# Dynamic filter of a spectral layer: the nine taps of a position laid side by side in SBUF, and ScalarE's work of a chunk ordered for three table loads

## The chip, the cores and the metric

One core of a Trainium2 chip runs the whole program in one launch. The metric is the device time of a launch in microseconds (us). The engines are TensorE (PE; its weight loads are PEld), VectorE (DVE), ScalarE (ACT), GpSimd (POOL) and SyncE (SP). TensorE's clock has two levels, 1.2 and 2.4 GHz; the profile shows the granted clock as a share of the full one, so 0.50 is 1.2 GHz.

## The reference, cut to what matters

The program computes a gated scan layer, a 2D spectrum, a dynamic filter of that spectrum, the inverse spectrum and a feed-forward layer. The change touches the dynamic filter alone. For 8 images, 64 channels and a spectrum of 256 rows by 129 columns (131 with the border):

```python
fgn_in = jnp.concatenate([mag, phase], axis=1)
h = jax.nn.gelu(conv2d(fgn_in, fgn1_w, fgn1_b, 'SAME', groups=C), approximate=False)   # 3x3, 64 channels
filters = conv2d(h, fgn2_w, fgn2_b, 'VALID')             # 1x1, 2 * 64 channels * 9 taps
mag_f, phase_f = jnp.split(filters, 2, axis=1)
mag_f = softmax over the nine taps; phase_f = softmax over the nine taps
fm = sum over taps of unfold_3x3(mag) * mag_f            # fp: the same with phase
fc = fm * cos(fp) + i * fm * sin(fp)
```

## The kernel before, in words

Six stages run one after the other; each is a block in which every engine follows its own instruction stream and waits on semaphores. The dynamic filter (`dynamic_filter`) works on the spectrum as a flat array: 8 images of 20 chunks (`N` = 160), a chunk of 10 tiles (`TILES`), a tile of 168 positions (`TILE`). The 128 partitions are 64 channels of magnitude and 64 of phase. Tiles alternate between two buffers (`t` = 0 or 1) of the logits in PSUM (`ps_logit`, three banks, three taps of 168 columns in each), of the exponentials (`terms`) and of the products (`products`). The loop goes by steps of two tiles, so tile 7 of a chunk is step 3 with `t` = 1.

For tile T the engines do this, in the order in which their streams are written:

- PE (L1011 to L1034): the logits of tile T+1 (`weigh`, L1016, nine matmuls, recorded as 18), once the exponentials of tile T-1 have freed that PSUM buffer; then three matmuls that subtract the maximum of tile T from its logits (L1026); then five or four taps of a convolution six steps ahead (`convolve`, L1007, 20 or 16 records).
- DVE (L1175 to L1191): the maximum over taps of tile T+1 (`find_max`, L1172, reads PSUM); exponentials times the 3x3 window, for tile T (L1186); the sum of the exponentials over taps (L1190, reads `terms`, where the nine values of a position lie 168 floats apart).
- ACT (L1059 to L1072): the exponentials of tile T from PSUM (L1063); a copy of the plane's window into PSUM for DVE (L1069); after an odd tile, two copies of the convolution's result into `hidden` (L1051).
- POOL (L1120 to L1134): the sum of the nine products as four adds of 672, 336, 168 and 168 elements (L1126, L1128, L1130, L1133).

A function written by hand, `between(n, tile)`, puts the end of the chunk before into the stream of the present one after the named tile: the logarithm and reciprocal of the weight sums on ACT (L1080, L1083, tile 1), the division on POOL (L1144, L1146, tiles 2 and 3), the clamp of the phase on DVE (L1197, tile 4), its absolute value and a copy on ACT (L1087, L1088, tile 5), the sine on ACT (L1093, tile 7), and two products on POOL (L1150, L1152, tiles 8 and 9). A second, `after`, puts gelu on ACT behind tile 3 (L1057): the last 672 positions of this chunk and the first 1008 of the next. ACT holds one table set at a time; gelu and the sine each need another set than the exponential and logarithm, so there are four loads in a chunk: before gelu, after gelu, before the sine, after the sine. SP loads the plane of a chunk three ahead and stores the result (L969, L977), both once per chunk.

## Time and profile before

| | us |
|---|---|
| median of 3 runs | 21034.83 |
| lowest and highest | 21032.3, 21045.36 |
| the profiled execution, its own time | 21044.92 |
| its span | 21043.1 |
| PE busy, of the span | 17608.9 (84%) |
| DVE busy | 15597.5 (74%) |
| ACT busy | 11882.1 (56%) |
| POOL busy | 9704.4 (46%) |

Busy shares of the whole span mix six stages. In the profile's 40 slices DVE stands at nine tenths or more from slice 14 to slice 32, which is the dynamic filter, and lower nearly everywhere else but at the beginning. Matmuls are pipelined and their ends are modelled, so a busy PE is not PE at its peak, and a few of their records can be missing.

### The profile page before, as it was taken

How to read it: one execution, taken by the hardware profiler on the slowest of the kernel's cores; microseconds unless marked ns; L12 is line 12 of the kernel's file. 1: busy time of each engine (PE TensorE's matmuls, PEld its weight loads, DVE VectorE, ACT ScalarE, POOL GpSimd, SP SyncE). 2: the span in 40 equal slices, each digit the busy share in tenths (PEclk: the TensorE clock that was granted, in tenths of full speed). 3: DMA queues.
4: the chain of work that ended last, by engine and by line, in shares of the span. 5: the costliest groups of instructions: out<-in, count | busy, mean ns of one | idle time of the engine just before them, and what ended most of it. 6: DMA issues, size and time to landing. Idle time of an engine off the chain costs nothing. (4 is left out here: it accounts for less than half of the span.)

```text
span 21043.1 us, 315281 instructions
## 1 busy us (share of the span) xinstructions
PE 17608.9 (84%) x107478; PEld 12840.6 (61%) x107478; DVE 15597.5 (74%) x13587; ACT 11882.1 (56%) x14272; POOL 9704.4 (46%) x8332
## 2 busy tenths in 40 slices
PE   1777768888887888888888888888888889999998
PEld 0333337777776666666666666666666679973333
DVE  7888864444446999999999999999999932224444
ACT  1777765455554555555555555555555532237776
POOL 0555541111113666666666666666666610002222
PEclk9999989999998898998888898888888989999999
DMA  7444433333332111111111111111111135544444
GB/s 277 159 158 160 157 128 81 79 81 79 77 81 46 31 31 29 29 29 29 29 29 30 32 30 29 29 29 29 29 29 30 31 109 149 151 159 184 181 185 169
DMA packets 986354, 1796.95 MB, mean 85 GB/s; under 512 B 47889, under 2 KB 837009, under 8 KB 878674
## 3 DMA queue, kind: packets, MB, share of 16 engines
q1 hardware_dynamic: 528722, 1109.94, 17.4%
q10 hardware_dynamic: 456704, 674.29, 10.7%
q8 instruction: 624, 10.22, 0.2%
q14 instruction: 304, 2.49, 0.0%
HBM read 970.85 MB, written 813.21 MB: 85 GB/s over the span
## 5 line engine op out<-in xcount | busy, mean ns | idle before, releaser
L1016 PE MATMUL df_ps_logit<-df_hidden,df_filter_w 65*128 (+1 forms) x28800 | 4889.1, 328 | 945.1 <-ACT df_terms L1063 813.2
L1016 PEld LDWEIGHTS df_ps_logit<-df_hidden,df_filter_w 65*128 65x128 f32 x28800 | 4445.3, 202 | 1441.8 <-issue 1438.2
L1190 DVE TENSOR_REDUCE df_sums<-df_terms 128x1512 f32 (+1 forms) x1600 | 4834.3, 3021 | 0.0
L1063 ACT ACTIVATE df_terms<-df_ps_logit 128x1512 f32<-128x1512 f32 x1600 | 2290.6, 1432 | 4002.8 <-PE df_ps_logit L1026 3960.5
L1126 POOL TENSOR_TENSOR df_partial<-df_products 128x672 f32<-128x672 f32 x1600 | 2592.9, 1621 | 2785.7 <-DVE df_products L1186 2781.4
L1007 PE MATMUL df_ps_conv<-df_plane,df_conv_w 128*64 128x168 f32 x28800 | 2815.4, 347 | 59.9 <-DMA df_plane<-polar_scratch 56.9
L1186 DVE TENSOR_TENSOR df_products<-df_terms,df_ps_window 128x1512 f32<-128x1512 f32 x1600 | 2755.8, 1722 | 146.2 <-ACT df_ps_window L1069 97.0
L1172 DVE TENSOR_REDUCE df_largest<-df_ps_logit 128x168 bf16<-128x1512 f32 x1600 | 2760.6, 1725 | 82.3 <-PE df_ps_logit L1016 77.3
L1007 PEld LDWEIGHTS df_ps_conv<-df_plane,df_conv_w 128*64 128x64 f32 x28800 | 2177.6, 156 | 1007.1 <-issue 888.9
L832 DVE COPY fs_mirrored<-fs_by_col 128x256 f32<-128x256 f32 x1024 | 719.0, 748 | 2026.9 <-ACT fs_by_col L744 2025.3
L1460 POOL TENSOR_TENSOR ff_x<-ff_y,ff_x 128x512 f32<-128x512 f32 x512 | 644.8, 1270 | 3369.8 <-DMA ff_x<-image_scratch 1838.3
L1026 PE MATMUL df_ps_logit<-df_largest,df_neg_identity 128*128 128x504 bf16 x4800 | 1562.6, 441 | 494.1 <-DVE df_largest L1172 491.5
L718 PE MATMUL fs_ps_spec<-fs_forward,fs_by_col 128*128 128x258 f32 x4096 | 1163.5, 434 | 474.9 <-issue 438.2
L1128 POOL TENSOR_TENSOR df_partial<-df_partial 128x336 f32<-128x336 f32 x1600 | 1440.8, 900 | 125.4
L718 PEld LDWEIGHTS fs_ps_spec<-fs_forward,fs_by_col 128*128 128x128 f32 x4096 | 866.9, 216 | 686.3 <-issue 488.8
L812 POOL TENSOR_TENSOR fs_work_a<-fs_work_a,fs_work_b 128x2064 f32<-128x2064 f32 x64 | 290.6, 4541 | 1850.6 <-ACT fs_work_b L760 1850.6
L1133 POOL TENSOR_TENSOR df_sums<-df_partial,df_products 128x168 f32 (+1 forms) x1600 | 952.9, 596 | 300.9 <-POOL df_partial L1130 295.1
L463 POOL TENSOR_TENSOR sc_y<-sc_x,sc_down 128x1024 f32<-128x1024 f32 x256 | 726.7, 2860 | 726.4 <-DVE sc_down L553 726.4
L1026 PEld LDWEIGHTS df_ps_logit<-df_largest,df_neg_identity 128*128 128x128 bf16 x4800 | 461.1, 108 | 967.2 <-DVE df_largest L1172 655.3
L718 PE MATMUL fs_ps_spec<-fs_forward,fs_mirrored 128*128 128x258 f32 x4096 | 1044.6, 400 | 0.0
L356 PE MATMUL sc_ps_upd<-sc_x,sc_w_fold 128*128 128x512 f32 x1024 | 634.0, 726 | 477.6 <-DVE sc_across L529 477.6
L704 PE MATMUL fs_ps_col<-fs_forward,fs_x 128*128 128x258 f32 x4096 | 976.2, 380 | 49.3 <-DMA fs_x<-xn_scratch 49.3
(171 smaller groups left out, 29501.8 us busy)
## 6 DMA issues: line engine op xcount, KB each, us to landing
df_plane<-polar_scratch SPq DMA_DIRECT2D x320, 486.0 KB, 6.0
filtered_scratch<-df_turned SPq DMA_DIRECT2D x320, 420.0 KB, 4.5
st_x<-in_x SPq DMA_DIRECT2D x64, 2048.0 KB, 7.3
sc_x<-in_x SPq DMA_DIRECT2D x128, 1024.0 KB, 4.8
y_scratch<-sc_y ACTq DMA_DIRECT2D x128, 1024.0 KB, 3.9
xn_scratch<-sc_xn ACTq DMA_DIRECT2D x128, 1024.0 KB, 3.9
fs_x<-xn_scratch SPq DMA_DIRECT2D x256, 512.0 KB, 4.6
image_scratch<-is_image ACTq DMA_DIRECT2D x256, 512.0 KB, 3.5
```

The lines of the kernel that those rows point to most:

```text
L704: ins = pe.matmul(ps_col[c % 2][:, wt, 0:2 * KW], x_in[c // LOAD][:, t, c % LOAD, wt * P:wt * P + P], forward[:, t, 0, :], start=(t == 0), ...
L718: ins = pe.matmul(ps_spec[c % 2][:, kt, 0:2 * KW], left, forward[:, wt, 0 if ri == 0 else 1 + kt, :], start=(wt == 0 and ri == 0), stop=(w ...
L1007: ins = pe.matmul(ps_conv[half * C:half * C + C, 0:TILE], conv_w[:, tap, :], plane[:, window:window + TILE], start=(tap == 0), stop=(tap = ...
L1016: ins = pe.matmul(ps_logit[t][:, tap // 3, tap % 3 * TILE:tap % 3 * TILE + TILE], filter_w[:, tap, :], hidden[:, bass.ds(n % 2 * CHUNK + a ...
L1026: ins = pe.matmul(ps_logit[t][:, b, 0:T3], neg_identity[:, :], largest[t][:, :].unsqueeze(1).to_broadcast([P, 3, TILE]), start=False, stop ...
L1063: act.activation(terms[t][:, :, :].rearrange("p (b c) q -> p b (c q)", b=3), logits(t), ACT.Exp).then_inc(exped, 1)
L1126: pool.tensor_tensor(partial[:, :, :], p[:, 0:4, :], p[:, 4:8, :], ALU.add).then_inc(sum_step, 1)
L1128: pool.tensor_tensor(partial[:, 0:2, :], partial[:, 0:2, :], partial[:, 2:4, :], ALU.add).then_inc(sum_step, 1)
L1133: pool.tensor_tensor(sums[:, 1, bass.ds(n % 2 * CHUNK + at(it, t), TILE)], partial[:, 0, :], p[:, 8, :], ALU.add).then_inc(sum_done, 1)
L1172: dve.tensor_reduce(largest[t][:, :], logits(t).rearrange("p b (c q) -> p q b c", q=TILE), AX.XY, ALU.max).then_inc(max_done, 1)
L1186: dve.tensor_tensor(products[t][:, :, :].rearrange("p (a b) q -> p a b q", a=3), w[:, :, :].rearrange("p (a b) q -> p a b q", a=3), window ...
L1190: dve.tensor_reduce(sums[:, 0, bass.ds(n % 2 * CHUNK + at(it, t), TILE)], w[:, :, :].rearrange("p k q -> p q k"), AX.X, ALU.add).then_inc( ...
```

## The change

`terms`, `products` and `partial` are laid out with the taps innermost: the nine values of a position are adjacent. ACT therefore reads the logits from PSUM in steps of 168 columns and writes SBUF without gaps; DVE's two SBUF reads and its write run without gaps, and it reads the window in PSUM in runs of three; POOL's four adds read runs of four, runs of two, and single elements out of every nine or four. Gelu of a whole next chunk (1680 positions) stands behind tile 7 (step 3), in front of the sine, and the tables are loaded for gelu, for the sine and for the exponential again: three loads. The logarithm and the reciprocal are cut in halves of 840 positions and spread over tiles 1 and 2; the divisions move to tiles 3 and 4, the clamp to tile 5, copy and absolute value to tile 6; both last products stand at tile 9.

```diff
-        terms = [m.sb(f"df_terms{t}", [P, TAPS, TILE]) for t in range(2)]
-        products = [m.sb(f"df_products{t}", [P, TAPS, TILE]) for t in range(2)]
-        partial = m.sb("df_partial", [P, 4, TILE])
+        terms = [m.sb(f"df_terms{t}", [P, TILE, TAPS]) for t in range(2)]
+        products = [m.sb(f"df_products{t}", [P, TILE, TAPS]) for t in range(2)]
+        partial = m.sb("df_partial", [P, TILE, 4])
-        logits = lambda t: ps_logit[t][:, :, 0:T3]
+        by_position = lambda t: ps_logit[t][:, :, 0:T3].rearrange("p b (c q) -> p q b c", q=TILE)
...
-                    pe.wait_ge(activated, n * 2 + (1 + (it >= LEAD)))
+                    pe.wait_ge(activated, n + 1)
...
-                    act.activation(terms[t][:, :, :].rearrange("p (b c) q -> p b (c q)", b=3), logits(t),
+                    act.activation(terms[t][:, :, :].rearrange("p q (b c) -> p q b c", b=3), by_position(t),
                                    ACT.Exp).then_inc(exped, 1)
...
                     if tile == 1:
-                        w = sums[:, 0, bass.ds(base, CHUNK)]
                         act.wait_ge(weight_summed, n * TILES + (TILES + 2))
-                        act.activation(w, w, ACT.Ln).then_inc(log_taken, 1)
-                        act.wait_ge(log_taken, n + 1)
                         act.sem_inc(log_seen, 1)
-                        act.activation(w, w, ACT.Exp, scale=-1.0).then_inc(inverted, 1)
-                    elif tile == 5:
+                        logarithm(0)
+                    elif tile == 2:
+                        logarithm(1)
+                        invert(0)
+                        invert(1)
+                    elif tile == 6:
                         act.wait_ge(filtered, n + 1)
-                        act.activation(turned[0:C, :], turned[C:P, :], ACT.Abs).then_inc(quarter_step, 1)
+                        act.sem_inc(log_seen, 1)
                         act.activation(sums[C:P, 1, bass.ds(base, CHUNK)], sums[0:C, 1, bass.ds(base, CHUNK)],
                                        ACT.Copy).then_inc(trig_done, 1)
+                        act.activation(turned[0:C, :], turned[C:P, :], ACT.Abs).then_inc(quarter_step, 1)
                     elif tile == 7:
...
-                    if it == LEAD - 2:
-                        ahead = LEAD if left else 0
-                        act.wait_ge(conv_copied, n * STEPS * 2 + ((STEPS + ahead) * 2 + 2))
-                        act.sem_inc(conv_seen, 1)
-                        activate(n, LEAD, STEPS)
+                    if it == STEPS - 2:
                         if left:
-                            activate(n + 1, 0, LEAD)
-                        act.preload_act_table_set("natural_log_exp_and_others")
+                            act.wait_ge(conv_copied, n * STEPS * 2 + (2 * STEPS * 2 + 2))
+                            act.sem_inc(conv_seen, 1)
+                            activate(n + 1)
+                            if first:
+                                act.preload_act_table_set("natural_log_exp_and_others")
...
-                    pool.tensor_tensor(partial[:, :, :], p[:, 0:4, :], p[:, 4:8, :], ALU.add).then_inc(sum_step, 1)
+                    pool.tensor_tensor(partial[:, :, :], p[:, :, 0:4], p[:, :, 4:8], ALU.add).then_inc(sum_step, 1)
...
-                    pool.tensor_tensor(partial[:, 0:2, :], partial[:, 0:2, :], partial[:, 2:4, :], ALU.add).then_inc(sum_step, 1)
+                    pool.tensor_tensor(partial[:, :, 0:2], partial[:, :, 0:2], partial[:, :, 2:4], ALU.add).then_inc(sum_step, 1)
...
-                    pool.tensor_tensor(partial[:, 0, :], partial[:, 0, :], partial[:, 1, :], ALU.add).then_inc(sum_step, 1)
+                    pool.tensor_tensor(partial[:, :, 0], partial[:, :, 0], partial[:, :, 1], ALU.add).then_inc(sum_step, 1)
...
-                    pool.tensor_tensor(sums[:, 1, bass.ds(n % 2 * CHUNK + at(it, t), TILE)], partial[:, 0, :],
-                                       p[:, 8, :], ALU.add).then_inc(sum_done, 1)
+                    pool.tensor_tensor(sums[:, 1, bass.ds(n % 2 * CHUNK + at(it, t), TILE)], partial[:, :, 0],
+                                       p[:, :, 8], ALU.add).then_inc(sum_done, 1)
...
-                                     ap=[list(first.ap[0]), [EDGE, 3], [1, 3], [1, TILE]])
+                                     ap=[list(first.ap[0]), [1, TILE], [EDGE, 3], [1, 3]])
...
-                                      w[:, :, :].rearrange("p k q -> p q k"), AX.X, ALU.add).then_inc(weight_summed, 1)
+                                      w[:, :, :], AX.X, ALU.add).then_inc(weight_summed, 1)
...
-                    if tile == 4:
+                    if tile == 5:
                         dve.wait_ge(stored, n * 32 + 16)
-                        dve.wait_ge(divided, n + 2)
+                        dve.wait_ge(divided, n * 2 + 3)
```

On PE only the number that `weigh` waits for is new: one gelu per chunk in place of two.

## Rows read from the trace of the kernel before

**Rows 1.** Windows: busy time of each engine, granted TensorE clock, DMA.

```profile
core 0: us, PE busy (x) PEld busy (x) DVE busy (x) ACT busy (x) POOL busy (x), PEclk, DMA share, GB/s
8000.00:15000.00 7000.00, 6035.84 (x42124) 4740.35 (x42122) 6873.15 (x3349) 4105.54 (x4428) 4782.38 (x4753) 0.89 0.13 30
9939.00:9955.00 16.00, 14.64 (x66) 11.07 (x66) 12.56 (x7) 4.75 (x6) 11.00 (x10) 0.50 0.33 75
10117.00:10123.00 6.00, 4.73 (x24) 2.84 (x25) 5.97 (x4) 4.61 (x4) 2.79 (x3) 0.50 0.01 3
```

**Rows 2.** Groups by line, 8000 to 15000 us (busy us, mean ns, idle before).

```profile
L1190 DVE TENSOR_REDUCE df_sums<-df_terms 128x1512 f32 x1081 | 3266.6, 3022 | 0.0
...
L1087 ACT ACTIVATE df_turned<-df_turned 64x1680 f32<-64x1680 f32 x108 | 172.6, 1598 | 107.4 <-DVE df_turned L1197 107.4
...
L1197 DVE TENSOR_SCALAR df_turned<-df_sums 64x1680 f32 x108 | 131.6, 1218 | 3.4
```

**Rows 3.** Tile `df_terms`: its exponentials (ns min/median/max, first and last start).

```profile
L1063 ACT ACTIVATE df_terms<-df_ps_logit x1600: 1431/1431/1437, 6593.4 to 16958.8; 128x1512 f32<-128x1512 f32 x178
```

**Rows 4.** Timeline, TensorE and ScalarE, full clock (start us, length us, engine).

```profile
10019.48 2.83 PE L1016 MATMUL df_ps_logit<-df_hidden,df_filter_w 65*128 x18
...
10022.14 0.80 PE L1026 MATMUL df_ps_logit<-df_largest,df_neg_identity 128*128 128x504 bf16 x3
...
10022.88 1.36 PE L1007 MATMUL df_ps_conv<-df_plane,df_conv_w 128*64 128x168 f32 x16
10023.04 1.43 ACT L1063 ACTIVATE df_terms<-df_ps_logit 128x1512 f32<-128x1512 f32 x1 [3.08 <-PE df_ps_logit L1026]
...
10024.61 2.83 PE L1016 MATMUL df_ps_logit<-df_hidden,df_filter_w 65*128 x18 [0.38 <-ACT df_terms L1063]
```

**Rows 5.** Timeline, VectorE: one tile.

```profile
10026.81 1.72 DVE L1186 TENSOR_TENSOR df_products<-df_terms,df_ps_window 128x1512 f32<-128x1512 f32 x1
...
10028.45 3.03 DVE L1190 TENSOR_REDUCE df_sums<-df_terms 128x1512 f32 x1
...
10031.39 1.72 DVE L1172 TENSOR_REDUCE df_largest<-df_ps_logit 128x168 bf16<-128x1512 f32 x1
```

**Rows 6.** Timeline, GpSimd: first sum of a tile, next work.

```profile
10034.83 1.62 POOL L1126 TENSOR_TENSOR df_partial<-df_products 128x672 f32<-128x672 f32 x1 [2.29 <-DVE df_products L1186]
...
10038.73 1.97 POOL L1144 TENSOR_TENSOR df_sums<-df_sums  x1
```

**Rows 7.** Timeline, ScalarE: the tile with the sine.

```profile
10062.64 1.43 ACT L1063 ACTIVATE df_terms<-df_ps_logit 128x1512 f32<-128x1512 f32 x1 [3.88 <-PE df_ps_logit L1026]
...
10063.96 0.60 ACT L1069 ACTIVATE df_ps_window<-df_plane 128x510 f32<-128x510 f32 x1
...
10065.31 1.28 ACT L1093 ACT_TABLE_LOAD   x1
...
10066.60 1.79 ACT L1093 ACTIVATE df_turned<-df_turned,df_quarter 128x1680 f32<-128x1680 f32 x1
...
10069.70 1.43 ACT L1063 ACTIVATE df_terms<-df_ps_logit 128x1512 f32<-128x1512 f32 x1
```

**Rows 8.** Timeline, TensorE: logits at low clock, and after a gap.

```profile
10005.56 5.41 PE L1016 MATMUL df_ps_logit<-df_hidden,df_filter_w 65*128 x18
...
10014.34 2.83 PE L1016 MATMUL df_ps_logit<-df_hidden,df_filter_w 65*128 x18
...
10071.33 4.74 PE L1016 MATMUL df_ps_logit<-df_hidden,df_filter_w 65*128 x18 [2.08 <-ACT df_terms L1063]
```

**Rows 9.** Groups by line, whole run: stepped and contiguous operands.

```profile
L463 POOL TENSOR_TENSOR sc_y<-sc_x,sc_down 128x1024 f32<-128x1024 f32 x256 | 726.7, 2860 | 726.4 <-DVE sc_down L553 726.4
...
L412 ACT ACTIVATE sc_gate<-sc_ps_gate,sc_bias 128x512 f32<-128x512 f32 x512 | 607.2, 1186 | 338.8 <-PE sc_ps_gate L351 327.2 <-DVE sc_down L553 8.1
...
L479 POOL TENSOR_TENSOR sc_feed<-sc_keep,sc_across 128x1024 f32<-128x1024 f32 x256 | 603.9, 2385 | 440.3 <-DVE sc_parts L219 408.5 <-DVE sc_across L529 31.8
...
L414 ACT ACTIVATE sc_keep<-sc_ps_gate,sc_neg_bias 128x512 f32<-128x512 f32 x512 | 335.7, 656 | 0.0
```

More of the change, by code:

```diff
@@ L885, in dynamic_filter @@
     AHEAD = STEPS + 1
-    LEAD = 3
     with ExitStack() as stack:
@@ L935, in chunk @@
                         if t == 1:
-                            after(n, it, left)
+                            after(n, it, left, first)
                         if not first:
@@ L1053, in copy_conv, with activate @@
                                        ACT.Identity, bias=conv_b[half * C:half * C + C, 0:1]).then_inc(conv_copied, 1)
-                def activate(n, lo, hi):
-                    h = hidden[0:C, bass.ds(n % 2 * CHUNK + lo * 2 * TILE, (hi - lo) * 2 * TILE)]
+                def activate(n):
+                    h = hidden[0:C, bass.ds(n % 2 * CHUNK, CHUNK)]
                     act.activation(h, h, ACT.Gelu).then_inc(activated, 1)
@@ L1075, in between, with logarithm, invert @@
                     base = n % 2 * CHUNK
+                    half = CHUNK // 2
+                    w_half = lambda h: sums[:, 0, bass.ds(base + h * half, half)]
+                    def logarithm(h):
+                        act.activation(w_half(h), w_half(h), ACT.Ln).then_inc(log_taken, 1)
+                    def invert(h):
+                        act.wait_ge(log_taken, n * 2 + (h + 1))
+                        act.sem_inc(log_seen, 1)
+                        act.activation(w_half(h), w_half(h), ACT.Exp, scale=-1.0).then_inc(inverted, 1)
                     if tile == 1:
-                        w = sums[:, 0, bass.ds(base, CHUNK)]
                         act.wait_ge(weight_summed, n * TILES + (TILES + 2))
-                        act.activation(w, w, ACT.Ln).then_inc(log_taken, 1)
-                        act.wait_ge(log_taken, n + 1)
                         act.sem_inc(log_seen, 1)
-                        act.activation(w, w, ACT.Exp, scale=-1.0).then_inc(inverted, 1)
-                    elif tile == 5:
+                        logarithm(0)
[4 more added lines that the diff above has]
+                    elif tile == 6:
                         act.wait_ge(filtered, n + 1)
-                        act.activation(turned[0:C, :], turned[C:P, :], ACT.Abs).then_inc(quarter_step, 1)
+                        act.sem_inc(log_seen, 1)
                         act.activation(sums[C:P, 1, bass.ds(base, CHUNK)], sums[0:C, 1, bass.ds(base, CHUNK)],
                                        ACT.Copy).then_inc(trig_done, 1)
+                        act.activation(turned[0:C, :], turned[C:P, :], ACT.Abs).then_inc(quarter_step, 1)
                     elif tile == 7:
@@ L1139, in between @@
                     first, second = (sums[:, 1, bass.ds(base + h * half, half)] for h in range(2))
-                    if tile == 2:
-                        pool.wait_ge(inverted, n + 1)
+                    if tile == 3:
+                        pool.wait_ge(inverted, n * 2 + 1)
                         pool.wait_ge(sum_done, n * TILES + (TILES + 2))
                         pool.sem_inc(inverse_seen, 1)
-                        pool.tensor_tensor(first, first, sums[:, 0, bass.ds(base, half)], ALU.mult)
-                    elif tile == 3:
+                        pool.tensor_tensor(first, first, sums[:, 0, bass.ds(base, half)], ALU.mult).then_inc(divided, 1)
+                    elif tile == 4:
+                        pool.wait_ge(inverted, n * 2 + 2)
+                        pool.sem_inc(inverse_seen, 1)
                         pool.tensor_tensor(second, second, sums[:, 0, bass.ds(base + half, half)], ALU.mult).then_inc(divided, 1)
-                    elif tile == 8:
+                    elif tile == 9:
                         pool.wait_ge(trig_done, n * 2 + 2)
@@ L1150, in between @@
                         pool.tensor_tensor(turned[:, 0:half], turned[:, 0:half], first, ALU.mult)
-                    elif tile == 9:
                         pool.tensor_tensor(turned[:, half:], turned[:, half:], second, ALU.mult).then_inc(result_done, 1)
@@ L1171, in find_max @@
                     dve.wait_ge(logit_mm, T + 1)
-                    dve.tensor_reduce(largest[t][:, :], logits(t).rearrange("p b (c q) -> p q b c", q=TILE),
+                    dve.tensor_reduce(largest[t][:, :], by_position(t),
                                       AX.XY, ALU.max).then_inc(max_done, 1)
@@ L1185, in tile_step @@
                     dve.wait_ge(sum_done, T + 1)
-                    dve.tensor_tensor(products[t][:, :, :].rearrange("p (a b) q -> p a b q", a=3),
-                                      w[:, :, :].rearrange("p (a b) q -> p a b q", a=3), window,
+                    dve.tensor_tensor(products[t][:, :, :].rearrange("p q (a b) -> p q a b", a=3),
+                                      w[:, :, :].rearrange("p q (a b) -> p q a b", a=3), window,
                                       ALU.mult).then_inc(multiplied, 1)
```

6 lines of the change are left out of this document (3 added, 3 removed).

## The prediction

> **What bounds the kernel now.** I read the windows first, then the groups by line, then timelines. In 7000 us inside the dynamic filter DVE is busy 6873 us, while PE has 6036 at a mean granted clock of 0.89, POOL 4782 and ACT 4106 [rows 1]. So DVE ends last. The first of 1600 exponentials starts at 6593.4 and the last at 16958.8 [rows 3]: 10365.4 / 1599 = 6.48 us per tile, 64.8 per chunk of ten, 160 chunks. DVE's instructions overlap by about 0.09 us, so I count from start to start [rows 5]: product 1.64, sum over taps 2.94, maximum 1.72 less the overlap, 1.64. That is 6.22 per tile, and with the clamp of 1.22 [rows 2] 63.4 per chunk; 1.4 us are gaps. The sum takes 3022 ns for the same 1512 elements for which product and maximum take 1.72 us [rows 2, 5].
>
> Next comes a loop between PE and ACT that must be read before one believes any gain on DVE. At full clock the logits of two successive tiles start at 19.48 and 24.61 [rows 4]: 5.13 us, although the next logits wait 0.38 us for the exponential. The loop is logits until the subtraction starts, 2.66; until the exponential starts, 0.90; exponential 1.43 and hand-over 0.14. The convolution (1.36, ending at 24.24) lies beside it. So the second bound is 51.3 us per chunk, if ACT is free each time and the clock is full.
>
> **The change, part by part.**
>
> *Sum over taps (L1190).* It removes the long step between the values that are added. Bounds: 2.94 if the addition itself is what is slow, 1.64 if it goes as the maximum, the same instruction kind on as many elements. I take 1.64: the maximum itself reads with that step, out of PSUM, so no work per element makes a reduction slow. DVE then needs 10 x 4.92 + 1.2 = 50.4 per chunk and falls behind the PE and ACT loop. It becomes the bound again from a sum of 1.73 upwards.
>
> *Exponential (L1063) and product (L1186).* The exponential reads PSUM in long steps and writes without gaps. Below, 1.43; above, what a stepped operand costs ACT elsewhere: L412, which writes with a step of nine floats, takes 1186 ns for 512 elements where L414 takes 656 [rows 9], 1.04 ns more per element, 1.57 us on 1512, giving 3.00. I take 1.43, since the nearest row is the maximum, which reads these very banks in this very order at 1.72 us [rows 5]. The product reads the window in PSUM in runs of three: 1.72 by that same row, 3.0 at worst.
>
> Here a rule of the Trainium skill speaks against the change: the page Advanced Engine Details and Errata, section PSUM Cachelines, says that PSUM has lines of 8 bytes and that every two consecutive elements should be contiguous. By it the exponential would be slower than 1.43 and the sum would be the last rival's below; by the row of the maximum it is not.
>
> *POOL's four adds.* From the first add to the next work 3.90 us [rows 6]; with four multiplications of 1.97 a chunk takes 10 x 3.90 + 7.9 = 46.9. Now they read with steps. L463 reads one input with a step of nine floats and takes 2860 ns for 1024 elements; L479 reads both without steps and takes 2385 [rows 9]: 0.46 ns per element and stepped input. The adds have 672 + 336 + 168 + 168 = 1344 elements. Below: one input of the last two, 0.15 us per tile; above: both inputs everywhere, 1.24. I take both inputs of the last two (336 x 0.93 = 0.3), because the first two read runs of four and two. POOL then needs 50 us per chunk, at most 59.3.
>
> Its lateness reaches others through the division. Counted from the exponential of a tile, the window copy ends at 1.92 [rows 7], the product at 3.7; tile 3's adds and division end at 3.7 + 4.2 + 2.0 = 9.9, tile 4's at 9.9 + 6.2 = 16.1, which is 5.8 after exponential 5. DVE is done with tile 5 at 5.3 and waits 0.5 for `divided` with everything behind it (the maximum of tile 7; two us of reserve). The clamp ends 7.0 after exponential 5, 1.9 after exponential 6, just when ACT is free for the copy. At the upper price it is 1.9 later. I take 0.3 per chunk, ends 0 and 1.9.
>
> *ACT's order.* Between two exponentials 5.13 us are free of cost. Tile 1: 2.67 up to the end of the copies [rows 7], and a half logarithm of about 0.9 (half of the 1.60 of L1087 [rows 2] and the fixed part). Tile 2: 1.92 + 3 x 0.9 = 4.6. Tile 6: 1.92 + 3.2 = 5.1. All fit. Tile 7 does not: today it holds load, sine, load and lasts 69.70 - 62.64 = 7.06 [rows 7]; gelu with its load adds 1.28 + 1.60, giving 9.94, and the next logits on PE wait for the exponential behind it. Over 5.13 that is 4.8 us per chunk that nothing hides, since no engine in the loop can catch up. The table load saved at tile 3, and the 7 us of ACT work there, had been under DVE's cover, and so the three loads bring nothing by themselves.
>
> *Clock.* In that hole PE idles 4.9 us. After 2.08 us idle the logits took 4.74 instead of 2.83, being partly at 1.2 GHz [rows 8]. At that level two logits start 14.34 - 5.56 = 8.78 apart [rows 8] against 5.13, so each us at low clock loses 0.42. Between 9938 and 10123 I read six such spells in the clock, 62 us together, the first and the last of them in [rows 1] (16 and 6 us): some 10 us each. Today DVE's bound covers them mostly; then it will not. One spell per chunk behind tile 7: 10 x 0.42 = 4.2, ends 2.5 and 6.7 from the two rows.
>
> *Without effect:* the wait of `weigh` on gelu. It is needed from tile 9 on, and gelu ends 5.6 us after exponential 7. SP's loads and stores hang on `windowed` and `result_done`; both last products now stand at tile 9, where the first did at 8, with a chunk until the clamp needs the store. Other stages are untouched.
>
> Sum per chunk: 51.3 + 4.8 + 4.2 + 0.3 = 60.6, against 64.8: 4.2 x 160 = 672. The profiled execution took 21044.9 (span 21043.1), so 20373; the median of the runs stands 10 lower, so 20,363.
>
> **Rivals.**
>
> 1. *The clock stays up across the hole.* Then 56.4 per chunk, 8.4 x 160 = 1344 less: 19,690. For it: the loop keeps PE busier than now. Against: falls follow gaps of 2 us today. 0.09.
> 2. *POOL's adds near their upper price.* The clamp's lateness costs 1.9 more and DVE's maximum some: 62.5, 20,670. It would need 1.8 us more per tile to pass 64.8. 0.05. The Trainium skill's page GPSIMD Engine Reference, section Performance pitfalls for Q7 kernels, gives about 2.9 in place of 1.9 cycles per element for reads stepping over 8 bytes; an estimate by that page is half as much again on all four adds, about 1.4 us per tile, and POOL at 61 per chunk would be the bound, near 20,450. L463's row shows only a fifth more, for one input.
> 3. *The sum is no faster* (the change would not do what it says). DVE stays at 63.4 plus its gaps, and part of the hole at tile 7 shows, about 2 us: 21,360. For it: 3022 ns is 1.9 cycles per element at 0.96 GHz, which an addition with its own latency could give. 0.05.
> 4. *The exponential reads PSUM slower; this one ends slower than before.* At 3.00 us the loop is 6.70 per tile: 67.0 + 4.8 + 4.2 + 0.3 = 76.3, 11.5 x 160 = 1840 more, 22,880. It decides from 0.42 us per exponential (4.2 / 10). For it: L412 against L414, ACT's own price of a step. Against: that is a step in a write to SBUF, and DVE reads the banks thus without loss. 0.12.
> 5. *Two spells at low clock per chunk*, as today: 64.8, about 21,030. 0.04.
>
> **How the numbers follow.** The forecast has 0.65. Its own range is 51.3 + 4.8 + 2.5 = 58.6 to 51.3 + 4.8 + 6.7 + 1.9 = 64.7 per chunk: 20,045 to 21,020. With the first rival below and the fifth above the range is 19,690 to 21,030; left out are rivals 3 and 4, 0.17. Faster by over 0.2% (42 us, about what a measurement of this kernel can tell from none) are the forecast but for its uppermost end, and rivals 1 and 2: 0.77. Within: 0.05. Slower: 0.18, rivals 3 and 4 and the upper edge of the fifth.
>
> **What would show it.** Right: L1190 near 1.7 us; L1063 at 1.43; tiles 5.13 apart in most of a chunk; one stretch of 9.9 on ACT with two activations and three loads; PE waiting about 4.9 us behind it, then logits of up to 5.4 us; DVE busy some 87% of the stage (52.9 of 60.6), waiting for the window copy. Wrong in size: another number of low-clock spells, L1126 to L1133 together above 4.5 us. Wrong in kind: L1063 above 1.8, L1190 near 3, or PE waiting for the maximum rather than for the exponential.

## The result, and the profile after

The changed kernel takes 20,900.9 us (median of 4 runs, 20,886.1 to 20,928.1) against 21,034.5: ratio 0.9937, 95% interval 0.992 to 0.9954. It is faster, by 134 us where 672 were forecast: a fifth of the expected saving, and only 130 us under the upper end of the range.

The same stretch as in [rows 1], after (busy time of each engine, granted clock):

```profile
core 0: us, PE busy (x) PEld busy (x) DVE busy (x) ACT busy (x) POOL busy (x), PEclk, DMA share, GB/s
8000.00:15000.00 7000.00, 6137.48 (x42801) 4925.37 (x42798) 5738.34 (x3403) 4056.42 (x4500) 4933.70 (x4828) 0.88 0.13 30
```

DVE went from 6873 to 5738 us busy in 7000, PE from 6036 to 6137 at a clock of 0.88. So DVE no longer bounds. The groups by line on the page (busy us, mean ns | idle before):

```profile
L1062 ACT ACTIVATE df_terms<-df_ps_logit 128x1512 f32<-128x1512 f32 x1600 | 2288.2, 1430 | 3888.4 <-PE df_ps_logit L1025 3886.2
...
L1182 DVE TENSOR_REDUCE df_largest<-df_ps_logit 128x168 bf16<-128x1512 f32 x1600 | 2759.7, 1725 | 514.1 <-PE df_ps_logit L1015 508.8
L1200 DVE TENSOR_REDUCE df_sums<-df_terms 128x1512 f32 (+1 forms) x1600 | 2752.7, 1720 | 280.7 <-POOL df_turned L1162 280.7
...
L1142 POOL TENSOR_TENSOR df_sums<-df_partial,df_products 128x168 f32 (+1 forms) x1600 | 1306.4, 817 | 299.8 <-POOL df_partial L1139 294.1
L1137 POOL TENSOR_TENSOR df_partial<-df_partial 128x336 f32<-128x336 f32 x1600 | 1301.2, 813 | 125.5
```

The sum over taps (L1200) takes 1720 ns where L1190 took 3022 [rows 2]; the exponential (L1062) stays at 1430. These three cost what was forecast. The tile `df_terms` in the whole run, and below it a wait of VectorE that is new (us, times):

```profile
L1062 ACT ACTIVATE df_terms<-df_ps_logit x1600: 1406/1431/1436, 6598.5 to 16804.1; 128x1512 f32<-128x1512 f32 x178
...
  POOL df_turned L1162: 280.7, 100
```

The exponentials now span 10,205.6 us against 10,365.4 [rows 3], 63.8 per chunk in place of 64.8. I took the starts of all 1600 exponentials from the timeline and formed the mean interval to the next one for each tile of a chunk (us, first chunk left out). The last row puts the terms of the forecast at the tiles for which they were meant:

| tile | 0 | 1 | 2 | 3 | 4 | 5 | 6 | 7 | 8 | 9 | chunk |
|---|---|---|---|---|---|---|---|---|---|---|---|
| before | 6.13 | 6.15 | 5.79 | 7.25 | 5.97 | 7.09 | 5.90 | 7.10 | 6.04 | 7.44 | 64.8 |
| after | 5.61 | 5.63 | 5.18 | 5.16 | 5.15 | 5.15 | 7.09 | 10.41 | 7.41 | 7.08 | 63.8 |
| forecast | 5.13 | 5.13 | 5.13 | 5.13 | 5.13 | 5.13 | 5.43 | 9.94 | together 14.46 | | 60.6 |

Four tiles (2 to 5) run within 0.05 of the loop's 5.13, as forecast; tiles 8 and 9 sum to 14.49. The shortfall of 3.2 us per chunk stands at tile 6 (1.66), at tiles 0 and 1 (0.98), at tile 7 (0.47) and, with 0.1, at the others. Below, the hole is the time for which PE idles because ScalarE's work behind an exponential lasts longer than the loop; in this kernel it lies at tile 7.

Tile 6 in the timeline (start, length, engine, line):

```profile
10008.69 1.98 POOL L1157 TENSOR_TENSOR df_sums<-df_sums  x1
10008.78 1.43 ACT L1062 ACTIVATE df_terms<-df_ps_logit 128x1512 f32<-128x1512 f32 x1 [2.48 <-PE df_ps_logit L1025]
...
10010.63 1.60 POOL L1135 TENSOR_TENSOR df_partial<-df_products 128x672 f32<-128x672 f32 x1
10010.82 2.30 DVE L1207 TENSOR_SCALAR df_turned<-df_sums 64x1680 f32 x1 [0.63 <-POOL df_sums L1157]
10012.31 1.42 POOL L1137 TENSOR_TENSOR df_partial<-df_partial 128x336 f32<-128x336 f32 x1
...
10013.36 1.60 ACT L1097 ACTIVATE df_sums<-df_sums  x1 [2.52 <-DVE df_turned L1207]
...
10014.95 1.44 PE L1025 MATMUL df_ps_logit<-df_largest,df_neg_identity 128*128 128x504 bf16 x3 [1.77 <-DVE df_largest L1182]
...
10016.49 1.42 ACT L1062 ACTIVATE df_terms<-df_ps_logit 128x1512 f32<-128x1512 f32 x1
```

The division L1157 ends at 10.67, 1.9 us after exponential 6 has begun, and the clamp L1207 begins then, under POOL's add L1135. It takes 2.30 us, against 1.22 [rows 2]: it ends 0.9 after L1135 does. L1137 behind it takes 1.42 against 0.75 elsewhere. The copy L1097 waits 2.52 us for it, PE waits 1.77 for the maximum that stands behind the clamp on DVE, and its clock is low already when it resumes (1.44 for three matmuls that take 0.80). Exponential 7 comes 7.71 after exponential 6, behind the copy and the absolute value (L1099), 3.37 after the clamp's end. Over the whole run it does so in nearly every chunk, so the clamp's end sets tile 6. The forecast had that end 1.9 after exponential 6; it lies at 4.35 in two chunks of three and at 2.73 in the third, for the second division ends 7.0 after exponential 5 in the two and 5.4 in the third (medians; 5.8 in the forecast).

Tiles 0 and 1:

```profile
10042.08 1.97 POOL L1162 TENSOR_TENSOR df_turned<-df_turned,df_sums 128x840 f32<-128x840 f32 x1
...
10044.25 1.73 DVE L1200 TENSOR_REDUCE df_sums<-df_terms 128x1512 f32 x1 [2.92 <-POOL df_turned L1162]
...
10047.68 0.81 PE L1025 MATMUL df_ps_logit<-df_largest,df_neg_identity 128*128 128x504 bf16 x3 [0.63 <-DVE df_largest L1182]
```

L1162, the second product, ends at 10,044.05. DVE's sum of the new chunk's first tile waits for it, 2.92 us (100 times in the run), since it writes into `sums` behind `result_done`; the maximum is late and PE waits 0.63.

The intervals also differ by a chunk's place in the loop body, which holds three chunks. Over the last tile of a body (median) 10.51, over that of the other two 5.14 and 5.13. There, in the timeline:

```profile
10087.39 1.43 ACT L1062 ACTIVATE df_terms<-df_ps_logit 128x1512 f32<-128x1512 f32 x1
...
10089.00 5.40 PE L1015 MATMUL df_ps_logit<-df_hidden,df_filter_w 65*128 x18 [5.02 <-ACT df_terms L1062]
...
10095.76 1.43 ACT L1062 ACTIVATE df_terms<-df_ps_logit 128x1512 f32<-128x1512 f32 x1 [6.45 <-PE df_ps_logit L1025]
...
10099.45 5.40 PE L1015 MATMUL df_ps_logit<-df_hidden,df_filter_w 65*128 x18 [1.35 <-issue]
...
10106.22 1.43 ACT L1062 ACTIVATE df_terms<-df_ps_logit 128x1512 f32<-128x1512 f32 x1 [7.11 <-PE df_ps_logit L1025]
```

Logits at low clock (5.40), then 1.35 us in which PE has no instruction, where the loop jumps back, then a second set at low clock. In the kernel before this interval was 10.39 too (5.61 and 6.03 in the others), which makes up most of the 1.4 us per chunk of "gaps" that the prediction counted there.

### The profile page after: what moved, and what is told of

It is laid out like the page before. It is cut to its first block and busy times, and to the rows that moved or that the text cites. A ratio compares the mean times of both kernels' runs of the same rounds, so it can differ in the third digit from the quotient of the medians.

```text
span 20903.2 us, 316180 instructions
## 1 busy us (share of the span) xinstructions
PE 17631.1 (84%) x107478; PEld 13007.5 (62%) x107478; DVE 13775.5 (66%) x13587; ACT 11717.0 (56%) x14272; POOL 9814.0 (47%) x8332
## 5 line engine op out<-in xcount | busy, mean ns | idle before, releaser
L1015 PE MATMUL df_ps_logit<-df_hidden,df_filter_w 65*128 (+1 forms) x28800 | 5107.3, 337 | 1032.5 <-ACT df_terms L1062 896.7
L1015 PEld LDWEIGHTS df_ps_logit<-df_hidden,df_filter_w 65*128 65x128 f32 x28800 | 4668.0, 210 | 1545.7 <-issue 1541.5
L1062 ACT ACTIVATE df_terms<-df_ps_logit 128x1512 f32<-128x1512 f32 x1600 | 2288.2, 1430 | 3888.4 <-PE df_ps_logit L1025 3886.2
L1135 POOL TENSOR_TENSOR df_partial<-df_products 128x672 f32<-128x672 f32 x1600 | 2577.0, 1611 | 2529.6 <-DVE df_products L1196 2529.5
L1196 DVE TENSOR_TENSOR df_products<-df_terms,df_ps_window 128x1512 f32<-128x1512 f32 x1600 | 2759.2, 1725 | 1023.4 <-ACT df_ps_window L1068 522.8
L1200 DVE TENSOR_REDUCE df_sums<-df_terms 128x1512 f32 (+1 forms) x1600 | 2752.7, 1720 | 280.7 <-POOL df_turned L1162 280.7
L1006 PE MATMUL df_ps_conv<-df_plane,df_conv_w 128*64 128x168 f32 x28800 | 2724.9, 339 | 61.1 <-DMA df_plane<-polar_scratch 57.0
L1006 PEld LDWEIGHTS df_ps_conv<-df_plane,df_conv_w 128*64 128x64 f32 x28800 | 2109.9, 150 | 938.3 <-issue 849.9
L1025 PE MATMUL df_ps_logit<-df_largest,df_neg_identity 128*128 128x504 bf16 x4800 | 1496.1, 425 | 234.2 <-DVE df_largest L1182 230.8
L1142 POOL TENSOR_TENSOR df_sums<-df_partial,df_products 128x168 f32 (+1 forms) x1600 | 1306.4, 817 | 299.8 <-POOL df_partial L1139 294.1
L1137 POOL TENSOR_TENSOR df_partial<-df_partial 128x336 f32<-128x336 f32 x1600 | 1301.2, 813 | 125.5
L463 POOL TENSOR_TENSOR sc_y<-sc_x,sc_down 128x1024 f32<-128x1024 f32 x256 | 726.4, 2859 | 724.9 <-DVE sc_down L553 724.9
L751 ACT ACTIVATE fs_spec<-fs_ps_spec,fs_tiny 128x516 f32<-128x516 f32 x512 | 352.5, 689 | 1120.4 <-PE fs_ps_spec L718 1116.2
```

What stands on the lines that cost most here:

```text
L1006: ins = pe.matmul(ps_conv[half * C:half * C + C, 0:TILE], conv_w[:, tap, :], plane[:, window:window + TILE], start=(tap == 0), stop=(tap = ...
L1015: ins = pe.matmul(ps_logit[t][:, tap // 3, tap % 3 * TILE:tap % 3 * TILE + TILE], filter_w[:, tap, :], hidden[:, bass.ds(n % 2 * CHUNK + a ...
L1025: ins = pe.matmul(ps_logit[t][:, b, 0:T3], neg_identity[:, :], largest[t][:, :].unsqueeze(1).to_broadcast([P, 3, TILE]), start=False, stop ...
L1062: act.activation(terms[t][:, :, :].rearrange("p q (b c) -> p q b c", b=3), by_position(t), ACT.Exp).then_inc(exped, 1)
L1135: pool.tensor_tensor(partial[:, :, :], p[:, :, 0:4], p[:, :, 4:8], ALU.add).then_inc(sum_step, 1)
L1137: pool.tensor_tensor(partial[:, :, 0:2], partial[:, :, 0:2], partial[:, :, 2:4], ALU.add).then_inc(sum_step, 1)
```

## The experiments

All times are medians of 4 or 5 runs; ratios are to the kernel before, run beside them (21,012 to 21,031), with their 95% intervals. Since the kernel before itself moved by some 20 us from one group of runs to the next, smaller differences between groups mean nothing. Intervals by tile are formed as above; "per chunk" is the stretch of all exponentials divided by the number of chunks.

**e1** puts the layout alone into the kernel before (the exponential and the product as in the change):

```diff
-        terms = [m.sb(f"df_terms{t}", [P, TAPS, TILE]) for t in range(2)]
+        terms = [m.sb(f"df_terms{t}", [P, TILE, TAPS]) for t in range(2)]
...
-                    pool.tensor_tensor(partial[:, :, :], p[:, 0:4, :], p[:, 4:8, :], ALU.add).then_inc(sum_step, 1)
+                    pool.tensor_tensor(partial[:, :, :], p[:, :, 0:4], p[:, :, 4:8], ALU.add).then_inc(sum_step, 1)
...
-                                      w[:, :, :].rearrange("p k q -> p q k"), AX.X, ALU.add).then_inc(weight_summed, 1)
+                                      w[:, :, :], AX.X, ALU.add).then_inc(weight_summed, 1)
```

> The layout of the changed kernel (taps innermost) with the order of ScalarE's, GpSimd's and VectorE's work of the kernel before: four table loads, gelu at tile 3. Theory A (the changed kernel's tile loop between PE and ACT is 5.13 us, and what is lost on it is lost at single tiles): per chunk 51.3, plus what ACT has too much at tile 1 (0.9), tile 3 (1.9), tile 5 (about 1.5) and tile 7 (1.9), plus 4 to 6 for spells at low clock: 62 to 64 us, 20,600 to 20,950 us in all, so within 300 us of the changed kernel. Rival B (the new order is what ate the gain, the layout alone brings it): at most 61 us per chunk, 20,450 us or less.

20,740 us, ratio 0.986 (0.9843 to 0.9876), 62.9 per chunk: theory A's range. The layout alone gives 290 us, and the new order takes 160 of them away. The clamp, which stands at tile 4 here, takes 1.03 us. Tiles 3 and 7 are at 7.31 and 7.21: two holes of 2.1, against one of 5.3 and tile 6's 2.0.

**e2** is the order alone, the changed kernel with the old layout:

```diff
-        terms = [m.sb(f"df_terms{t}", [P, TILE, TAPS]) for t in range(2)]
+        terms = [m.sb(f"df_terms{t}", [P, TAPS, TILE]) for t in range(2)]
...
-                                      w[:, :, :], AX.X, ALU.add).then_inc(weight_summed, 1)
+                                      w[:, :, :].rearrange("p k q -> p q k"), AX.X, ALU.add).then_inc(weight_summed, 1)
```

> The order of the changed kernel with the layout of the kernel before. Theory A: VectorE's sum over taps is back at 3.02 us, VectorE needs 6.22 us per tile and 63.4 per chunk, and part of the hole at tile 7 shows: 66 to 68 us per chunk, 21,200 to 21,550 us. Rival B (order makes no difference while VectorE bounds): 21,030 us as before.

21,812 us, ratio 1.0368 (1.0351 to 1.0386), 69.5 per chunk, slower than either theory: tiles 4 and 5 at 6.31 and 6.34 as expected, but tile 6 at 8.11 and tiles 8 and 9 at 7.83 and 7.13. With DVE as the bound I had priced neither tile 6 nor the low clock in full. The two parts do not add: the new order costs 160 us with the new layout and some 780 with the old one.

**e3** moves one product back to tile 8:

```diff
-                    elif tile == 9:
+                    elif tile == 8:
                         pool.wait_ge(trig_done, n * 2 + 2)
                         pool.sem_inc(trig_seen, 1)
                         pool.tensor_tensor(turned[:, 0:half], turned[:, 0:half], first, ALU.mult)
+                    elif tile == 9:
```

> The changed kernel with the first of GpSimd's two last products back at tile 8. Theory A: VectorE's sum of a chunk's first tile waits for result_done, which the two products at tile 9 make late (281 us over the run, 1.8 per chunk); with one of them at tile 8 that wait is under 0.3 us per chunk, the intervals between exponentials at tiles 0 and 1 fall from 5.6 to 5.2, and the clamp comes earlier: 1 to 1.5 us less per chunk, 160 to 240 us less than the changed kernel, 20,660 to 20,740. Rival C (the clock eats what is saved: low-clock time grows as waits shrink): under 60 us less.

20,817 us, ratio 0.9896 (0.9879 to 0.9912): 84 less than the changed kernel, between the theories. Tile 1 fell from 5.63 to 5.15 and tile 6 from 7.09 to 6.15, together 1.4 us, so the cause is shown: the second division ends 5.4 after exponential 5 in nearly every chunk, and the clamp 2.7 after exponential 6. Tile 0 hardly moved (5.61 to 5.52). Tiles 8 and 9 rose from 7.41 and 7.08 to 8.33 and 7.49, together 1.3. So rival C has the mechanism: low clock takes back most of it.

**e4** fills the hole:

```diff
+                    if it == STEPS - 1 and t == 1 and steps_left >= AHEAD:
+                        for _ in range(24):
+                            pe.matmul(ps_conv[:, TILE:BLK], neg_identity[:, :],
+                                      neg_identity[:, 0:(BLK - TILE) // 4].unsqueeze(1).to_broadcast([P, 4, (BLK - TILE) // 4]),
+                                      start=False, stop=False, skip_group_check=True)
```

> The changed kernel with 24 added matmuls (128x344 bf16 into unused columns of the convolution's bank, 0.14 us each, 3.4 us at full clock) in the hole that PE has behind tile 8; their output is used by nothing. Theory A: the hole lasts 4.9 us and PE's clock falls in it; filled, the logits behind it take 2.83 instead of 5.41 and the intervals at tiles 8 and 9 fall from 7.4 and 7.1 to near 5.2: 3 to 4 us less per chunk, 500 to 640 us less than the changed kernel, near 20,300. Rival C (the clock does not follow PE's idling there, or is already low when the hole begins): no change, or up to 3.4 us more per chunk, 20,900 to 21,450.

20,609 us, ratio 0.9801 (0.9785 to 0.9817): 292 less, at a whole-run clock of 0.941 in place of 0.91. PE's timeline behind one hole:

```profile
10050.45 3.67 PE L1023 MATMUL df_ps_conv<-df_neg_identity 128*128 128x344 bf16 x24
10055.81 2.83 PE L1015 MATMUL df_ps_logit<-df_hidden,df_filter_w 65*128 x18 [1.68 <-ACT df_terms L1067]
```

The logits are back at 2.83 after 1.68 us idle. Median intervals at tiles 8 and 9 are 5.18 and 5.13, means 6.11 and 6.54. At tile 8 the mean is higher because in part of the chunks the clock is low before the hole begins, from tile 6 on; at tile 9 it is the jump's (9.09 over the last tile of a body, 5.28 and 5.29 in the other two places), which this edit does not touch. Some half of the expected size.

**e5** has six chunks in a loop body:

```diff
-            whole = (N - 3) // 3 * 3
+            whole = (N - 3) // 6 * 6
...
-                for ahead in range(1, 4):
+                for ahead in range(1, 7):
```

> The changed kernel with six chunks in a loop body in place of three, so 26 jumps back in place of 52; the work and its order are the same. Theory A: the interval between the last exponential of a body and the first of the next is long (10.4 us against 5.2 in the two other chunks) because PE gets nothing for 1.4 us at the jump and its clock stays low for one tile more; half the jumps cost 26 x 5.2 = 135 us less, 80 at least. Rival D (every third chunk is long because of the phase of the clock, not of the jump): within 40 us of the changed kernel.

20,771 us, ratio 0.9875 (0.9859 to 0.9892): 130 less, the size of theory A, but by two causes. The intervals at tile 9 fell by 0.40, 64 us in all, and tile 0 by 0.22. And tiles 2 to 5 run at 5.05 in place of 5.13, which I had not expected: the parity `n % 2` in the address of `hidden` is a constant in a body of even length, while in a body of three PE's queue computes it before each set of logits. The rows of the changed kernel, which e5 has not:

```profile
L1015 PEldq FUSED_REGOPS  x1560: 46/46/128, 6650.9 to 16594.7; - x195
```

From the end of an exponential to the start of the logits that wait for it, it is 0.14 us with these rows and 0.05 without; the rest of the tile's loop is as before. So the gain stands where they were.

**e6** joins e3 and e4.

> e3 and e4 together: the first of the last products at tile 8, and 24 idle matmuls in the hole. Theory A (e3 saved 1.4 us per chunk at tiles 1 and 6 and lost 1.3 of it at tiles 8 and 9 to low clock): with the clock held up the 1.4 stays: 60.2 to 60.6 us per chunk, about 20,350 in all. Rival E (the two savings are independent and simply add as measured, 84 + 292): 20,525.

20,465 us, ratio 0.9728 (0.9712 to 0.9745), 61.0 per chunk, between A and E. The savings help one another (436 us, where the two alone add up to 376), though not fully; tile 6 is back at 6.61.

**e7** and **e8** add one table load to ScalarE, the first at tile 4, the second at tile 7:

```diff
+                    elif tile == 4:
+                        act.preload_act_table_set("natural_log_exp_and_others")
```

```diff
                     elif tile == 7:
...
+                        act.preload_act_table_set("gelu_and_others")
                         act.preload_act_table_set("natural_log_exp_and_others")
```

> The changed kernel with one table load more on ScalarE (1.28 us, the set that is active already) at tile 4, where ScalarE has nothing but the tile's own work. Theory A (a tile has 3 us of ScalarE time free beside the loop of 5.13): no change, within 40 us. Rival F (work on ScalarE costs its own length wherever it stands): 205 us more.

> The changed kernel with one table load more on ScalarE (1.28 us; the set named is not used by anything before the next load) at tile 7, in the hole. Theory A: the interval at tile 7 grows by 1.28 us, 160 x 1.28 = 205 us more in all, 180 to 260 with what the clock adds. Rival G (the hole is covered by something else that is late as well): under 80 us more.

e7: 20,948 us, ratio 0.9963 (0.9949 to 0.9977), 47 more than the changed kernel; the interval at tile 4 is 5.15 as without it and the chunk 63.87 against 63.83. The 47 us are just over theory A's 40, but the profiled runs differ by far less and the two ratio intervals touch, so they are not clear of noise. e8: 21,218 us, ratio 1.009 (1.0073 to 1.0106), 317 more, over theory A's 260; tile 7 grew by 1.10, tiles 8 and 9 by 1.48, and tiles 1 and 6 fell by 0.6. So the same 1.28 us of ScalarE costs between nothing and 0.3 us per chunk at one tile (47 / 160) and 2 us at another.

**e9** is e6 with twelve chunks in a body (the edit of e5, with 12 and 13 in place of 6 and 7).

> e6 with twelve chunks in a loop body (13 jumps back in place of 52). The six-chunk body showed two effects: fewer jumps (pos 9 went from 7.08 to 6.68), and 5.05 in place of 5.13 us per tile, since the parity of a chunk is a constant there and PE needs no register work between the exponential and its logits. Theory A: three quarters of 1.7 us per chunk for the jumps and 0.5 for the register work: 59.2 us per chunk against 61.0, about 20,170 in all. Rival H (a long body is fetched late and PE waits for instructions more often): 20,400 or more.

20,157 us, ratio 0.9588 (0.9572 to 0.9604), 59.2 per chunk, as theory A had it, though the sum came out in part by luck. Against e6, tiles 9 and 0 fell by 1.60, tile 8 by 0.37 and tiles 1 to 5 by 0.40 together, more than expected; but tile 6 rose from 6.61 to 7.09 and tile 7 by 0.11. GpSimd has less time per chunk here and is late again: its second division ends 6.7 after exponential 5 (median), where it was 5.4 in e3, although the products are still apart.

**e10** is e9 with divisions (POOL) and clamp (DVE) one tile earlier:

```diff
-                    if tile == 3:
+                    if tile == 2:
...
-                    elif tile == 4:
+                    elif tile == 3:
...
-                    if tile == 5:
+                    if tile == 4:
```

> e9 with the two divisions at tiles 2 and 3 and the clamp at tile 4. Theory A (the interval at tile 6, 6.6 in e6, is long because ScalarE waits for the clamp, which VectorE does late and in 2.3 us in place of 1.2): the copy of tile 6 no longer waits, the interval at tile 6 falls to 5.1 to 5.2: 1 to 1.5 us per chunk, 160 to 240 us less than e9. Rival I (the clamp takes 2.3 us wherever it stands and its delay moves to another tile): under 80 us less.

20,230 us, ratio 0.9619 (0.9603 to 0.9635): 73 more than e9, and theory A missed. Against e9, tile 6 fell from 7.09 to 5.77 and tile 5 rose from 5.07 to 6.17: the wait has moved one tile forward, and the clamp still takes 2.42 (rival I). Tiles 8 and 9 rose from 5.71 and 5.57 to 6.10 and 6.08, 0.9 that I put down to low clock.

**e11** is e10 with gelu back at tile 3, in the two parts of the kernel before, and ten idle matmuls at each hole:

```diff
+                    if it == LEAD - 2:
+                        ahead = LEAD if left else 0
+                        act.wait_ge(conv_copied, n * STEPS * 2 + ((STEPS + ahead) * 2 + 2))
+                        act.sem_inc(conv_seen, 1)
+                        activate(n, LEAD, STEPS)
+                        if left:
+                            activate(n + 1, 0, LEAD)
+                        act.preload_act_table_set("natural_log_exp_and_others")
...
-                    if it == STEPS - 1 and t == 1 and steps_left >= AHEAD:
-                        for _ in range(24):
+                    if it in (LEAD - 1, STEPS - 1) and t == 1 and steps_left >= AHEAD:
+                        for _ in range(10):
```

> e10 with gelu back at tile 3 in two pieces and with a load before and after it (four loads per chunk), so two holes of about 1.9 us at tiles 3 and 7 in place of one of 4.8, with 10 idle matmuls behind each. Theory A (a hole costs what ScalarE's work exceeds the tile's free 3 us by, and two tiles have twice the free time): 3.9 in place of 5.1 us per chunk: 160 to 200 us less than e10, with one table load more. Rival J (table loads cost what they last): 1.28 us per chunk more, 205 us more than e10.

19,586 us, ratio 0.9317 (0.9302 to 0.9333), 55.6 per chunk, 644 less than e10 and faster than both kernels of the case. Tiles 3 and 7 at 7.08 and 7.20, all others between 5.05 and 5.49. The direction is A's; the size is more than three times it. Of the 4.3 us less per chunk, 1.0 stands at tiles 3 and 7, which is theory A's own part (1.2 expected). At tiles 8 and 9 it is 1.6: the low clock behind the hole has gone there, and what is left at tile 9 is the jump's (10.14 over the last tile of a body, 5.05 to 5.28 in its other eleven chunks). The other 1.6 stand at tiles 5 and 6, where the clamp no longer holds anything up. The edit also changes how much of a hole PE idles (1.6 us in e10, 0.5 to 0.6 here), so it does not tell by itself two holes from better filled ones.

**e12** is e3 with `pool.wait_ge(filtered, n + 1)` behind the second division, so that POOL's add starts after the clamp.

> e3 with one wait more: GpSimd, behind the second division, waits until VectorE's clamp is done before it adds the products of the next tile. Theory A (what is left at tile 6 in e3, 6.15 - 5.13 = 1.0 us, is the clamp lasting 2.31 us in place of 1.22, since GpSimd's running add and the clamp keep each other out): the clamp takes 1.22 us again, the interval at tile 6 falls to 5.1 to 5.3; 60 to 160 us less than e3, according to what low clock takes back. Rival K (the clamp is slow for another reason, its place or its data): 2.31 us as before, and the same time or more, for the wait delays GpSimd.

20,698 us, ratio 0.9849 (0.9833 to 0.9866), 119 less than e3 (100 by the ratios); tile 6 fell from 6.15 to 5.24. The clamp's duration (ns min/median/max), e3 first, then e12:

```profile
L1208 DVE TENSOR_SCALAR df_turned<-df_sums x160: 1032/2309/2356, 6697.0 to 16773.4; 64x1680 f32 x156, 64x1680 f32<-64x1680 f32 x4
```

```profile
L1209 DVE TENSOR_SCALAR df_turned<-df_sums x160: 1031/1032/1034, 6686.4 to 16627.1; 64x1680 f32 x156, 64x1680 f32<-64x1680 f32 x4
```

**e13** is e11 without the idle matmuls.

> e11 without its idle matmuls. Theory A (gaps of 2 us on PE let its clock fall in part of the cases, as in the kernel before): one to two us per chunk more behind tiles 3 and 7, 19,750 to 19,900. Rival L (with holes this small PE is busy enough by itself): within 60 us of e11, 19,530 to 19,650.

20,273 us, ratio 0.965 (0.9634 to 0.9666): 687 more than e11, far beyond both; the chunk is at 59.9, with tiles 4 and 5 at 6.30 and 5.74 and tiles 8 and 9 at 6.84 and 6.09. First e13, a gap of 2.16 us, then logits that are slower; then e11, the idle matmuls, 0.46 us idle, full clock:

```profile
10059.56 4.28 PE L1016 MATMUL df_ps_logit<-df_hidden,df_filter_w 65*128 65x168 f32 x18 [2.16 <-ACT df_terms L1063]
10063.64 1.47 PE L1026 MATMUL df_ps_logit<-df_largest,df_neg_identity 128*128 128x504 bf16 x3
```

```profile
10064.49 1.63 PE L1024 MATMUL df_ps_conv<-df_neg_identity 128*128 128x344 bf16 x10
10066.58 2.83 PE L1016 MATMUL df_ps_logit<-df_hidden,df_filter_w 65*128 65x168 f32 x18 [0.46 <-ACT df_terms L1068]
```

**e14** is e11 with e12's wait.

> e11 with GpSimd's wait for the clamp as in e12. In e11 tiles 5 and 6 are at 5.07 and 5.24, so little is left there: theory A expects 0 to 40 us less than e11, since VectorE has caught up behind the hole of tile 3. Rival M (a clamp of 2.3 us still delays something in e11): 100 us less or more.

19,585 us, ratio 0.9323 (0.9308 to 0.9339): the same as e11, 55.6 per chunk. The clamp takes 1.03 us in place of 1.83 (median) and nothing comes of it: behind the hole of tile 3 DVE has room for the slow one.

## Why the prediction was wrong in size

The main mechanism was right: DVE stops being the bound, and the loop between PE and ACT with one hole takes its place. Wrong were terms beside it. The step that put both last products at tile 9 at nothing failed, and the lateness at tile 6 was put at 0.3 us per chunk where 1.96 were measured. Step by step:

- *Sum, exponential, product*: right. L1200 at 1720 ns, L1062 at 1430, L1196 at 1725. The Trainium skill's page Advanced Engine Details and Errata, section PSUM Cachelines, has it that every two consecutive elements should be contiguous for best throughput; the trace does not agree for this read: ScalarE reads PSUM in steps of 168 columns at 1430 ns, no slower than before.
- *DVE no longer the bound, loop of 5.13*: right, tiles 2 to 5.
- *The hole at tile 7*: right in kind, 5.28 over the loop in place of 4.8. The rest is PE's and the copies' lateness at low clock (argued, not tested alone). e8 shows that nothing covers it.
- *Low clock, 4.2 at tiles 8 and 9*: 4.23 measured, but the agreement is luck. The forecast was one spell in every chunk; over the loop, tiles 8 and 9 take 3.7 us more in the first chunk of a body, 0.7 in the second and 8.3 in the third. What the third has more is the loop's jump back, which I never looked for; it adds 1.35 us and a second tile at low clock there, and 1.3 at the next chunk's tile 0. Averages over the stage hid it under DVE's "gaps".
- *Without effect: both products at tile 9*: this step failed. I followed `result_done` to the clamp and the store and missed the wait in front of L1190's write, and I did not count what two products in a row do to GpSimd's own work of the next chunk. With the products apart (e3), tile 1 loses its excess (0.48), and tile 6 half of its own. The excess of tile 0 is not of this kind: it stands in the chunk behind the loop's jump (6.42 there, 5.19 and 5.22 in the other two places) and stays in e3; with twelve chunks in a body (e9) tile 0 is at 5.17.
- *Lateness at tile 6, 0.3 with ends 0 and 1.9*: 1.96 measured (7.09 over 5.13). Two terms were missing. One is the step above: with the products apart, tile 6 is at 6.15, so GpSimd's lateness from tile 9 still reached the division and the clamp, 0.94. The other is the clamp, which takes 2.31 beside a running add of POOL; kept apart from it, tile 6 is at 5.24, another 0.91. What is then left, 0.11, is less than the 0.3 of the forecast. I had priced the clamp at 1.22 from a kernel in which it stood at another tile.
- *POOL's adds*: 0.3 per tile forecast, 0.08 measured: L1135, L1137, L1139 and L1142 sum to 3.74 us against 3.66 in the groups by line of before. One add rose, the last (L1133, now L1142), whose inputs lie 16 and 36 bytes apart: from 538 to 816 ns in the median, shown below (its mean before, 596, holds some of up to 1150). The three others fell, 1621 to 1611, 900 to 813 and 539 to 496, though L1139 too reads both inputs in steps of 16 bytes; so a price per stepped input, as I took it from L463, does not describe them. The Trainium skill's page GPSIMD Engine Reference, section Performance pitfalls for Q7 kernels, gives half as much again for reads that step by more than 8 bytes. The trace agrees on L1142 (+52%) and not on L1139; and the first two adds read neighbours first, so the estimate of half as much again on all four took that rule too far.

```profile
L1133 POOL TENSOR_TENSOR df_sums<-df_partial,df_products x1600: 537/538/1150, 6600.6 to 16969.7; 128x168 f32 x173, 128x168 f32<-128x168 f32 x5
```

```profile
L1142 POOL TENSOR_TENSOR df_sums<-df_partial,df_products x1600: 808/816/852, 6605.5 to 16813.2; 128x168 f32 x173, 128x168 f32<-128x168 f32 x5
```

- *The sum*: 4.2 us per chunk were to be saved and 1.0 were. The failed steps sit in the order of the work and in the loop's jump, not in the layout: e1 has the layout alone at 290 us, more than the whole change. One of my own signs of a mechanism missed was there to be seen: PE still waits for the maximum, 231 us in the run (492 before), beside 897 for the exponential.

What stays open: why the clock is low before the hole in some chunks and not in others of the same place in the body, the part of tile 7 beyond 9.94, and what one hole, two holes and the idle matmuls are each worth, since no run has one hole without idle matmuls in the body of twelve.

## What to carry to other kernels

Once the busiest engine is relieved, read the next loop by the tile, not by the mean: form the interval between two recurrences of one instruction for each place of the loop body, and price jumps, waits and moved steps there. Work that shares a tile's free time costs next to nothing until that time is used up, and more than its length after that (e7, e8). Two holes of 2 us with a table load more beat one of 5 when both had idle matmuls in them (e11); two holes without them came out level with one hole that had them (e13 against e10). For a moved step, list every wait on each semaphore that it raises. And where a short gap on PE is unavoidable, matmuls that nobody reads can be worth more than the work saved elsewhere (e13).

## What the runs showed of the hardware

- TensorE's clock decided more than any duration. The stretch 8000 to 15000 us of e11, then of e13:

```profile
8000.00:15000.00 7000.00, 6638.03 (x51775) 5333.21 (x51773) 6509.43 (x3914) 4815.19 (x5432) 5680.36 (x5555) 0.99 0.15 35
```

```profile
8000.00:15000.00 7000.00, 6350.49 (x45624) 5130.76 (x45618) 5988.94 (x3627) 4474.69 (x5031) 5276.64 (x5148) 0.91 0.14 32
```

0.99 against 0.91, and 687 us, for 20 idle matmuls per chunk.
- VectorE's clamp and a GpSimd add keep each other out: the clamp takes 1.03 us alone (e12), 2.31 beside a running add (e3), and the add that comes while the clamp runs is stretched in turn, 1.42 in place of 0.75. VectorE's other work beside the same adds is not: in the changed kernel all 1600 of its sums last between 1712 and 1730 ns. The Trainium skill's page Advanced Engine Details and Errata, section VectorE Performance Modes, says that the second Vector port is shared with GpSimd, and that GpSimd's instructions and those of VectorE that use both ports block each other; these rows agree.
- VectorE's sum over nine floats a step of 672 bytes apart took 3022 ns, adjacent ones 1720.
- Register work of 46 ns in PE's queue went with a hand-over from exponential to logits of 0.14 us in place of 0.05, and so with a loop of 5.13 in place of 5.05 (e5).
- The jump back of the hardware loop leaves PE 1.35 us without an instruction; with the low clock behind it, the tile interval there is 10.51 us (median) in place of 5.14. In bodies of twelve chunks (e9) the mean interval at tile 9 is 10.25 at the end of a body and between 5.05 and 5.81 in its other eleven chunks.
